# Attention scores from fp32r parts in 48 rows, two heads in the halves of the TensorE array, and a mask added by TensorE

## What was changed

Queries and keys are stored as two fp32r parts (the rounded value and its remainder) instead of three bf16 parts. The product of a head then takes 3 slots of 16 rows (part times part, part times remainder, remainder times part) instead of 6, so 48 rows instead of 96, plus 3 rows for the maxima in the second pass. Of two heads one lies in rows 0 to 50, the other in rows 64 to 114, and their matmuls follow each other and write different PSUM banks. The causal mask of a diagonal tile is added in PSUM by four small bf16 matmuls (two for each head; 64 columns, or more in the tiles that hold several blocks), so that VectorE uses one plain reduction for every tile. Blocks of 256 and 128 columns are put together in tiles of 512, which makes 38 tiles for a step instead of 48. The tiles are issued in pairs, at most two pairs in a unit.

```diff
-SLOTS = 6
+SLOTS = 3
 SR = SLOTS * DK
+HALF = 64
@@ first phase, VectorE
-                rest_of(0)
                 for m in range(4):
-                    dve.wait_ge(rest1, 4 * j + m + 1)
-                    nc.vector.tensor_copy(qkp[:, m, 1, :], rest[:, m, :]).then_inc(part2, 1)
-                    if m < 3:
-                        rest_of(m + 1)
-                    dve.wait_ge(part2, 4 * j + m + 1)
-                    nc.vector.tensor_tensor(qkp[:, m, 2, :], rest[:, m, :], qkp[:, m, 1, :],
-                                            ALU.subtract).then_inc(part3, 1)
+                    dve.wait_ge(part1, 4 * j + m + 1)
+                    nc.vector.tensor_tensor(qk2[:, m, 1, :], ps_p[:, m % 2, :], qk2[:, m, 0, :].bitcast(F32),
                                             ALU.subtract).then_inc(rest1, 1)
@@ attention phase, the order of the maxima tiles
+    FULL = [("full", qb, j) for qb in range(4, 8) for j in range(2)]
+    WIDE = [("diag", qb, j) for qb in (3, 7, 2, 6) for j in range(2)]
+    BOTH = [("diag", 1, None), ("diag", 5, None), ("diag", 0, None)]
+    A_SLOTS = [[WIDE.pop() if i % 2 else FULL.pop() for i in range(n)] for n in (2, 2, 0, 0, 2, 2, 2, 2, 2, 2, 0, 0)]
+    for u in (2, 3, 10):
+        A_SLOTS[u].append(BOTH.pop())
@@ VectorE
-                        nc.vector.tensor_tensor_reduce(src, src, mask[:, CH - w:], 1.0, NEG,
-                                                       ALU.add, ALU.max, dst).then_inc(a_read, 1)
+                    nc.vector.tensor_reduce(dst, src, AX_X, ALU.max).then_inc(a_read, 1)
@@ TensorE
-            def a_tile(n, k, t):
+            def a_pair(n, k, t):
...
+                for x, (q, i, at, kc, w) in enumerate(parts):
+                    for e in range(2):
+                        rows = slice(HALF * e, HALF * e + SR)
+                        last[e] = nc.tensor.matmul(banks[e][:, at:at + w],
+                                                   qst[k][rows, q // 4, i, P * (q % 4):P * (q % 4) + P],
+                                                   kst[k][rows, kc, i, 0:w], start=x == 0, stop=kind == "full",
+                                                   skip_group_check=True)
+                if kind != "full":
+                    copies = CH // wide if j is None else 1
+                    for half in range(2):
+                        for e in range(2):
+                            rows = slice(HALF * e, HALF * e + HALF)
...
+                            last[e] = nc.tensor.matmul(out, pick[rows, half, :], mask[rows, half, 0:copies, :],
+                                                       start=False, stop=True, skip_group_check=True)
...
                 for hh in heads:
...
+                    j, e = divmod(hh, 2)
+                    at = (j - heads[0] // 2) * (CH - c0)
+                    rows = slice(HALF * e, HALF * e + SR + PARTS)
...
                 score_pair(n, k, u, 0, tail)
-                for t in tiles[:wide]:
-                    a_tile(n + 2, a_k, t)
+                for t in tiles[:1]:
+                    a_pair(n + 2, a_k, t)
                 if UNIT_PAIRS[u] == 2:
                     score_pair(n, k, u, 1, tail)
-                for t in tiles[wide:2 * wide]:
-                    a_tile(n + 2, a_k, t)
+                for t in tiles[1:]:
+                    a_pair(n + 2, a_k, t)
```

More of the change, by code:

```diff
@@ L268, in cut_weight @@
             def cut_weight(n):
-                w, wh, wl = WEIGHTS[n]
+                w, wh, wl = (tensor[:] for tensor in WEIGHTS[n])
+                if n == 2:
+                    w = w.rearrange("p k (x s e) -> p (k x) e s", s=HALF // 2, e=2)
+                    wh, wl = (tensor.rearrange("p k (x e s) -> p (k x) e s", s=HALF // 2, e=2) for tensor in (wh, wl))
                 dve.wait_ge(w_in[n], 16)
-                nc.vector.tensor_copy(wh[:], w[:]).then_inc(w_cut_h, 1)
+                nc.vector.tensor_copy(wh, w).then_inc(w_cut_h, 1)
                 dve.wait_ge(w_cut_h, n + 1)
-                nc.vector.tensor_tensor(wl[:], w[:], wh[:].bitcast(F32), ALU.subtract).then_inc(w_cut, 1)
+                nc.vector.tensor_tensor(wl, w, wh.bitcast(F32), ALU.subtract).then_inc(w_cut, 1)
             def cut_x(i):
@@ L322, in cut_qk @@
             def cut_qk(j):
-                def rest_of(m):
+                for m in range(4):
                     dve.wait_ge(part1, 4 * j + m + 1)
-                    nc.vector.tensor_tensor(rest[:, m, :], ps_p[:, m % 2, :], qkp[:, m, 0, :],
+                    nc.vector.tensor_tensor(qk2[:, m, 1, :], ps_p[:, m % 2, :], qk2[:, m, 0, :].bitcast(F32),
                                             ALU.subtract).then_inc(rest1, 1)
-                rest_of(0)
-                for m in range(4):
-                    dve.wait_ge(rest1, 4 * j + m + 1)
-                    nc.vector.tensor_copy(qkp[:, m, 1, :], rest[:, m, :]).then_inc(part2, 1)
-                    if m < 3:
-                        rest_of(m + 1)
-                    dve.wait_ge(part2, 4 * j + m + 1)
-                    nc.vector.tensor_tensor(qkp[:, m, 2, :], rest[:, m, :], qkp[:, m, 1, :],
-                                            ALU.subtract).then_inc(part3, 1)
             cut_weight(0)
@@ L468, in phase_attention @@
         + [(1, kb, P * (kb - 4)) for kb in range(4, 8)]
[L471 to L477, removed]
+    FULL = [("full", qb, j) for qb in range(4, 8) for j in range(2)]
[4 more added lines that the diff above has]
+        A_SLOTS[u].append(BOTH.pop())
+    A_TILES = [(*slot, e) for slots in A_SLOTS for slot in slots for e in range(2)]
+    A_FIRST = [2 * sum(len(slots) for slots in A_SLOTS[:u]) for u in range(UNITS)]
     TURN_AFTER = 5
@@ L482, in phase_attention @@
     DIAGONAL = [u for u, (c, kb, _) in enumerate(B_UNITS) if kb // 4 == c]
-    Q_PART = [0, 0, 0, 1, 1, 2]
-    K_PART = [0, 1, 2, 0, 1, 0]
+    Q_PART = [0, 0, 1]
+    K_PART = [0, 1, 0]
     NB = 4
-    LOADS = 2 * SLOTS + 1
+    LOADS = 4 * SLOTS + 1
     NP = 4
@@ L499, in sem @@
             return ctx.enter_context(nc.semaphore("p2_" + name))
-        qst = [sb(f"q{n}", [P, 2, HG, CH], BF16) for n in range(NB)]
-        kst = [sb(f"k{n}", [P, 2, HG, CH], BF16) for n in range(NB)]
+        qst = [sb(f"q{n}", [P, 2, 2, CH], F32R) for n in range(NB)]
+        kst = [sb(f"k{n}", [P, 2, 2, CH], F32R) for n in range(NB)]
         vst = [sb(f"v{n}", [P, 2, TT, HG, VW]) for n in range(NB)]
@@ L505, in phase_attention @@
         osb = sb("osb", [P, 2, CH])
-        mask = sb("mask", [P, CH])
+        pick = sb("pick", [P, 2, P], BF16)
+        mask = sb("mask", [P, 2, 4, HALF], BF16)
+        ones = sb("ones", [PARTS, 2 * 2 * CH])
         ident = sb("ident", [P, P], BF16)
@@ L521, in phase_attention @@
         ones_in = sem("ones_in")
+        masks = sem("masks")
+        masks_in = sem("masks_in")
         pool_c = sem("pool_c")
@@ L557, in pair_heads, with before, by_half, a_width @@
             return range(per * half, per * half + per)
-        def max_slot(qb, kc):
-            return qb + 4 * kc
+        def before(t):
+            return t - NA if t >= NA else max(x for x in range(len(A_TILES)) if x % NA == t) - len(A_TILES)
+        def by_half(tile):
+            return tile[:].rearrange("p q (e j) -> p q e j", e=2)
+        def a_width(qb):
+            return P * (qb % 4 + 1)
         @block.sync
@@ L568, in load @@
                     for slot in range(SLOTS):
[L569 to L572, removed]
+                        for e in range(2):
+                            row = HALF * e + DK * slot
+                            src = S["qkr"][w, bass.ds(2 * b, 2), part[slot], k // 2,
+                                           64 * (k % 2) + 32 * e:64 * (k % 2) + 32 * e + 32, :]
+                            sp.dma_start(st[row:row + DK].bitcast(F32).rearrange("d c j n -> d c (j n)"),
+                                         src.rearrange("c (d j) n -> d c (j n)", j=2)).then_inc(loaded[k], 16)
                 sp.dma_start(vst[k][:].rearrange("p c t h d -> p c (t h d)"),
@@ L578, in max_rows @@
                 sp.wait_ge(s_read, at + 3)
[L579 to L582, removed]
+                for e in range(2):
+                    row = HALF * e + SR
+                    for c in range(2):
+                        sp.dma_start(qst[k][row:row + PARTS, c].bitcast(F32).rearrange("a j n -> a (j n)"),
+                                     mrow[2 * PARTS * e:2 * PARTS * e + 2 * PARTS, CH * c:CH * c + CH])                            .then_inc(rows_in[k], 16)
             def store(b, k, c):
-                sp.wait_ge(o_out, 8 * b + 2 * k + c + 2)
+                wait_alone(sp, passed, o_out, 8 * b + 2 * k + c + 2)
                 sp.dma_start(S["o"][2 * b + c, k], osb[:, c, :]).then_inc(o_st[c], 16)
@@ L599, in body @@
                 store(b, 3, 1)
-            for k in range(3):
+            sp.wait_ge(masks, 1)
+            sp.dma_start(pick[HALF:P], pick[0:HALF]).then_inc(masks_in, 16)
```

(109 more changed lines are left out.)

41 lines of the change are left out of this document (20 added, 21 removed).

## The program it belongs to

```python
t = _pixel_unshuffle_tokens(x)
h = gelu(t @ w1 + b1); y = h @ w2 + b2
h = layernorm(y) * gamma + beta                       # 16 x 1024 x 256
q, k, v = (proj(q_heads), proj(k_heads), proj(v_heads))  # of layernorm(h); 16 heads of 16
scores = jnp.einsum('bhqd,bhkd->bhqk', q, k) / sqrt(16)
scores = jnp.where(causal, -jnp.inf, scores)
h = h + jnp.einsum('bhqk,bhkd->bhqd', softmax(scores), v) @ output_proj.T
h = h + ffn(layernorm(h))                             # quantized, 704 hidden
```

## The kernel as it stood

| | before |
|---|---|
| median of 3 runs | 3837.3 us |
| the profiled execution | 3832.3 us, span 3830.6 us |
| TensorE busy | 3513.5 us (92%) |
| VectorE busy | 3245.9 us (85%) |
| ScalarE busy | 2072.4 us (54%) |
| GpSimd busy | 1347.8 us (35%) |
| mean granted TensorE clock | 0.973 |
| DMA | 363.14 MB, 95 GB/s |

### One profiled run, no edit

One profiled execution on the slowest core, in us unless ns is written; L12 is line 12 of the kernel. 1 busy time (PEld: TensorE's weight loads), 2 busy tenths in 40 slices (PEclk: granted clock), 3 DMA queues, 4 the chain that ended last, 5 costly groups with the idle time before them and its releaser, 6 DMA issues. The chain is left out here.

```text
span 3830.6 us, 84505 instructions
## 1 busy us (share of the span) xinstructions
PE 3513.5 (92%) x23033; PEld 1956.9 (51%) x23080; DVE 3245.9 (85%) x8282; ACT 2072.4 (54%) x2702; POOL 1347.8 (35%) x1754
## 2 busy tenths in 40 slices
PE   8999999999958999999999999999999897687998
PEld 7888888888842333333333333333332686232444
DVE  7888888888858888988888989888895598898998
ACT  2332222333213676676766767666676322686876
POOL 3444444444431222222122222222212244464777
PEclk9999999999977999999999999999999999898999
DMA  2222222222253454554544545455451686000333
GB/s 90 100 95 82 93 95 100 100 100 84 86 123 58 76 93 83 88 88 80 96 76 88 89 80 96 76 89 88 82 94 39 227 286 222 0 0 11 110 110 121
DMA packets 202636, 363.14 MB, mean 95 GB/s; under 512 B 22913, under 2 KB 123009, under 8 KB 202241
## 3 DMA queue, kind: packets, MB, share of 16 engines
q1 hardware_dynamic: 202496, 361.79, 40.3%
HBM read 208.08 MB, written 152.04 MB: 94 GB/s over the span
## 5 line engine op out<-in xcount | busy, mean ns | idle before, releaser
L683 ACT ACTIVATE p_prob<-p_ps_s 128x1024 f32<-128x1024 f32 (+2 forms) x1280 | 1145.4, 936 | 542.9 <-PE p_ps_s L789 542.0
L741 DVE CUSTOM_DVE_ANT_0 p_ps_a<-p_ps_a,p_mask 128x128 f32<-128x128 f32 (+3 forms) x2048 | 976.0, 512 | 180.7 <-PE p_ps_a L766 167.8
L766 PE MATMUL p_ps_a<-p_k,p_q 96*128 96x512 bf16 (+3 forms) x3072 | 888.4, 336 | 74.2 <-DVE p_mx L741 44.6
L649 POOL TENSOR_SCALAR_AFFINE_SELECT p_prob<-p_prob 128x512 f32<-128x512 f32 x512 | 326.1, 637 | 1399.2 <-ACT p_prob L683 1399.2
L766 PEld LDWEIGHTS p_ps_a<-p_k,p_q 96*128 96x128 bf16 x3072 | 292.0, 97 | 867.4 <-DVE p_mx L741 598.9
L789 PE MATMUL p_ps_s<-p_q,p_k 99*128 99x512 bf16 (+3 forms) x3072 | 709.1, 328 | 18.2 <-ACT p_mrow L672 6.5
L745 DVE TENSOR_REDUCE p_mx<-p_ps_a 128x1 f32<-128x512 f32 x1024 | 696.5, 687 | 29.7 <-PE p_ps_a L766 24.8
L805 PE MATMUL p_ps_o<-p_prob,p_v 128*17 128x512 f32 (+3 forms) x6144 | 652.1, 493 | 3.7 <-ACT p_osb L692 2.5
L789 PEld LDWEIGHTS p_ps_s<-p_q,p_k 99*128 99x128 bf16 x3072 | 275.2, 98 | 154.7 <-ACT p_mrow L672 21.8
L1351 PE MATMUL p_ps_gu<-yt,wgt 128*128 (+2 forms) x751 | 231.1, 388 | 68.2 <-DVE p_z L1460 32.0
L741 DVE DVE_READ_ACCUMULATOR2_ANT p_mx<- 128x1 f32 x2048 | 289.5, 141 | 2.4 <-issue 2.4
(11 more groups left out here) (175 smaller groups left out, 6018.8 us busy)
## 6 DMA issues: line engine op xcount, KB each, us to landing
scratch_qk<-p_qkp SPq DMA_DIRECT2D x128, 384.0 KB, 2.6
p_q<-scratch_qk SPq DMA_DIRECT2D x384, 128.0 KB, 4.3
p_k<-scratch_qk SPq DMA_DIRECT2D x384, 128.0 KB, 7.1
scratch_h<-p_h SPq DMA_DIRECT2D x64, 512.0 KB, 3.3
scratch_o<-p_osb SPq DMA_DIRECT2D x128, 256.0 KB, 4.7
p_o<-scratch_o SPq DMA_DIRECT2D x32, 1024.0 KB, 7.1
p_h<-scratch_h SPq DMA_DIRECT2D x64, 512.0 KB, 4.4
scratch_v<-p_vsb SPq DMA_DIRECT2D x32, 544.0 KB, 3.6
```

The costliest lines, as they stand in the source:

```text
L649: nc.gpsimd.affine_select(out=part, in_=part, compare_op=ALU.is_ge, fill=0.0, base=0, pattern=[[0, HG], [1, P]], channel_multiplier=-1).th ...
L683: nc.scalar.activation(prob[u % NP][:, heads[0]:heads[-1] + 1, c0:] .rearrange("p (a b) n -> p a b n", a=2), ps_s[:, pair_bank(k, at), :, ...
L741: nc.vector.tensor_tensor_reduce(src, src, mask[:, CH - w:], 1.0, NEG, ALU.add, ALU.max, dst).then_inc(a_read, 1)
L766: nc.tensor.matmul(ps_a[:, t % NA, 0:w], qst[k][0:SR, qb // 4, hh, P * (qb % 4):P * (qb % 4) + P], kst[k][0:SR, kc, hh, 0:w], start=True, ...
```

## Timing with the edit

The edit cost 2.3% of the run time.

The changed kernel takes 3918.68 us (median of 4 runs, 3914.74 to 3921.96) against 3834.25 us for the kernel before (4 runs beside it). The ratio is 1.0226, with a 95% interval from 1.021 to 1.0241. It is slower by 84 us.

A forecast was written before the change was run, and what follows sets the result against it. The prediction took TensorE as the nearly always busy engine in attention, with VectorE close behind. From 3837 us it took 115 for the steps, 5 for attention's start and 50 for the first phase: 3667 us, range 3530 to 3800.

The forecast's parts named there:

- the first phase gains 50 us: First phase: VectorE loses two operations per block, so TensorE waits less for normalized tokens; 1.6 us in each of 32 chunks.
- the start of attention gains 5 us: Start of the attention phase: 5 us less, besides the 115 us over 64 steps.
- the halves of the array overlap, so score and maxima matmuls cost half: Attention, TensorE: the two halves work at once, so these matmuls take about 8 us less of TensorE for a step.
- The strongest way that was named to a slower kernel: Attention: halves do not overlap, masks and small blocks add about 3 us a step; 3977 us; slower by over 0.2%: 0.11.
- a full unit remains a loop of about its old length, 2.8 us: Full unit: second pair 0.25, values 0.99, scores 0.24, first pair 0.58, reduction 0.69, wait 0.1, together 2.8 us.
- the gain is 1.8 us of a step, from the units with one pair or none: Attention: VectorE has less to do in these units; a step takes 26.2 us, 115 us less over 64 steps.
- TensorE stays at full clock: Attention: taken for granted in the forecast times, with no term, size or chance of its own.
- masks and small blocks cost about 2 us of TensorE in a step: Attention, TensorE: some 2 us added for a step, set against about 8 us saved on score and maxima matmuls.

## Looking back

### Why the prediction was wrong

The measured outcome is 84 us slower, where 170 us faster had been forecast. The main cause: maxima tiles are issued in pairs that ask for two of three PSUM banks at once, and both pairs of a unit stand ahead of the values in TensorE's order. TensorE and VectorE then wait for each other in turn in every unit with two pairs, and the idle time of TensorE costs it its clock as well. With the tiles issued singly and one of four moved behind the values, and all else of the change kept, the kernel took 3749.5 us instead of 3918.7, less than the 3832.9 us of the kernel before. In the attention steps the two were not tried apart; moving the second pair behind the values, with pairs kept, gave nothing (3936.7 us). The pairs alone do cost time: in the maxima of the first two steps, where no values stand, TensorE waited 30.8 us for VectorE with pairs and 0.9 us with single tiles.

An attention step below is one image and four heads, in 12 units; a full unit has 512 queries and two pairs of maxima tiles, a light unit one pair or none. The steps of the forecast, one by one:

- **That the first phase gains 50 us.** Right, and somewhat low. Attention began 61 us earlier, and TensorE's waits for the normalized tokens fell from 69.6 to 12.8 us. That fits the reason given, that VectorE was off TensorE's path there but in the chain of the norms.
- **That the start of attention gains 5 us.** Wrong. The maxima of the first two steps, taken ahead of all else, lasted 64.6 us instead of 49.3, with 37 waits of TensorE for VectorE, 0.83 us each, at half clock. With single tiles they lasted 45.9 us. The forecast had the overlap there and not the pairs' waits.
- **That the halves of the array overlap, so score and maxima matmuls cost half.** Right. Two matmuls of 512 columns took 0.24 us from start to start instead of 0.44. The strongest way that was named to a slower kernel, that they don't overlap and the kernel takes 3977 us, is not what happened; that the time of 3918.7 us came out near it is chance.
- **That a full unit remains a loop of about its old length, 2.8 us.** This step was seen and mis-sized: the loop took 3.00 us. The second pair took 0.34 us and not 0.25, the scores behind the values 0.33 and not 0.24, and the 0.16 us of masks stood on the loop and had not been counted in it; the path over VectorE was shorter, 1.18 us instead of 1.37. Some 0.1 us seems to go with each change between the halves and the whole array: without the masks the second pair took 0.44 us up to the values.
- **That the gain is 1.8 us of a step, from the units with one pair or none, so that a step takes 26.2 us.** This is the term that failed. Taken between the starts of the values blocks, the four intervals of light units gave 0.7 us. The two units that got two pairs in place of three tiles took 1.2 us more, the six others 0.4 us more, and the step at full clock was 28.65 us. The estimate had looked at what the light units lose and not at what two others get.
- **That TensorE stays at full clock.** The forecast had no term for the clock, and this cost most. Before, from 1500 to 2500 us, TensorE was busy for 972 us of 1000 and the clock was 1.00; after, it was busy for 862 of 1000, with a wait of 0.54 us in each full unit, the clock was 0.94, and a full unit in the half-clock stretches took 4.70 us. That made up to 81 of the 119 us that attention lost. With the second half of the scores computed three times within that wait, so that TensorE did more, the clock was 1.00 and the kernel took 3850.9 us, 68 us less, 67 of them in the attention steps. The Trainium skill, TensorE: Matmul & The Clock Gate, section A second HAM failure mode: psum-queue depth-cycling, tells of a kernel that lost its clock by short idle times between matmul groups while it cycled through PSUM banks; the trace here agrees.
- **That masks and small blocks cost about 2 us of TensorE in a step.** Of the right order: with the scores computed three times, at full clock, leaving out the masks made a step 1.1 us shorter (3769.2 us instead of 3850.9).

Put together, the TensorE time that the overlap set free did not shorten the step, since TensorE was not alone on the path any more: it turned into waits for VectorE, and these into half-clock stretches. It is not the reductions alone: with the values moved between the two pairs, VectorE was idle for only 0.20 us in a full unit of 2.76 us, but the light units grew, the clock fell oftener, and the kernel took 3936.7 us. Nor are they free: with the scores thrice, reducing half the columns took another 132 us off, to 3718.9 us.

### What to carry to other kernels

When TensorE work shrinks on a path that it shares with another engine, write down the loop of the two through their PSUM banks, with everything that stands in TensorE's queue between asking for a bank and getting the next; try asking for banks one at a time, with the long block of matmuls behind some of the requests, not behind all; the two together paid here. Then count the idle time that TensorE will have: if it was full before, its clock is part of the old time, and a small wait in every unit can cost more in clock than in waiting. A matmul repeated within the wait is a cheap way to measure that part. See also how the work is spread over the units: what is taken from the light ones goes to others.

### What the runs showed of the hardware

- Doing the same score matmuls three times made the kernel 68 us faster: the granted clock from 1500 to 2500 us went from 0.94 to 1.00, and the time at half clock in 63 steps from 231 to 33 us.
- The busy share alone doesn't tell whether the clock falls. With the values between the pairs TensorE showed 898 us busy of 1000 and a clock of 0.93; in the change it showed 862 and 0.94. Matmuls at half clock look longer, so a fallen clock raises the busy share.
- With single tiles and the scores twice, TensorE was held up by up to 3.5 us where the loop over images turns, with no wait that the profile shows, and these steps took 34 to 39 us instead of 27.7. Each of the 14 waits looked at has a packet of the instruction DMA queue in it, which lands 1.6 to 1.9 us before TensorE goes on. The kernel with the scores thrice and the tiles in pairs has more instructions (88613 in the profile against 86432) and no step of this kind. That the loading of instructions is the cause is not shown.
- Two 48-row fp32r matmuls of 512 columns in the two halves of the array took 0.24 us together, from start to start, when matmuls of the same form stood around them; a pair that stood first took 0.34 us, and one followed by the values 0.44 us.
